# Causal mask added by VectorE during the read-out of the scores, instead of by four mask matmuls per image

## The chip, the cores and the metric

One core of a Trainium2 chip runs the whole program in one launch. A core has five engines that run their own instruction streams side by side: TensorE (PE, matmuls into PSUM), VectorE (DVE), ScalarE (ACT), GpSimd (POOL) and SyncE (SP, which issues the DMAs here). They wait for one another through semaphores. The metric is the device time of the launch in microseconds; lower is better.

## What is computed

The program is one small transformer block in three phases: a tokenizer that builds 64 images of 65 tokens with 512 channels, causal attention over each image, and a feed-forward part with experts. The change touches attention alone, which the reference computes as follows (16 heads of width 32, `s` is 65):

```python
Q, K, V = (proj(Wq, bq), proj(Wk, bk), proj(Wv, bv))
scores = jnp.einsum('bhqd,bhkd->bhqk', Q, K) / scale
causal = jnp.triu(jnp.ones((s, s), dtype=bool), k=1)
scores = jnp.where(causal[None, None], -jnp.inf, scores)
attn = jax.nn.softmax(scores, axis=-1)
ctx = jnp.einsum('bhqk,bhkd->bhqd', attn, V)
...
out = jnp.einsum('bsd,ed->bse', ctx, Wo) + bo
```

It is preceded by a layer norm of the tokens and its result is added to them.

## The kernel before

`attention_phase` takes four images at a time, a *quad*; there are 16 quads. `quad` on each engine is one quad's program. Quads 0, 13, 14 and 15 are written out, quads 1 to 12 run as a loop of six turns with two quads each (`run_quads`, L605).

**The softmax path of one image** (index `b` in the quad). PE writes the scores of all 16 heads into four PSUM banks, `SCORES` to `SCORES + 3`, 65 rows (queries) by 4 heads x 65 keys each. It does so in two sets of four matmuls: first L907, identity (`eye_bf`) times the mask (`causal`, 0 or -1e30), which starts the accumulation, and then L910, queries times the keys of four heads laid out block by block (`k_diag`), which adds to it. In the f32 format a matmul of the source shows as two in the trace. GpSimd builds `k_diag` (L681) once the scores of the image before are done. VectorE reads the four banks twice: the maximum per row and head (L802, into `top`) and the subtraction of it (L804, into `probs` in SBUF). ScalarE takes the exponential in place (L724). VectorE sums it (L808). PE transposes `probs` in sixteen small matmuls (L917) into the same four banks; ScalarE and VectorE copy two banks each to `probs_t` (L727, L810). PE multiplies with the values (L928, the *context matmuls*), and VectorE divides by the sums (L823, L827).

**The work beside it.** So that PE has something to do while the softmax runs, the projections of the next quad and the output of the last one are cut into *units* and laid between these steps by a table, `SLOTS` (L560 to L574). Per image there are four *projection units* ("heavy": twelve matmuls of 128x260, L870) and four *turning units* ("light": four transposes). Five of them stand between the scores and the transposes of `probs`, in the order heavy, light, heavy, light, heavy; three (light, heavy, light) stand between the transposes and the context matmuls. Which ones they are gives four kinds of image, called here by the index in the quad:

- kind A (`b` = 0): v projections of the next quad, and `ct`, turning of the contexts of the last quad (copied as `c_hi` by ScalarE and as `c_lo` by VectorE, L745)
- kind B (`b` = 1): output projection `wo` of the last quad, and `vt`, turning of v (copied as `v_rows` by VectorE, L747)
- kind C (`b` = 2): k projections, and `ot`, turning of the output (added into `resid` by VectorE, L752)
- kind D (`b` = 3): q projections, and `xt`, turning of the normed rows of the quad after the next (copied as `b_x_hi` by ScalarE and `b_x_lo` by VectorE, L745)

In the first quad there is no last quad, and in the last two there are no next ones; their units are missing.

**The banks.** The units share three PSUM banks, `WORK` to `WORK + 2`, in turn: each takes the one that has rested longest, the bank of the unit three before it, and PE waits until that unit has been copied. So the third heavy unit of an image waits for the copies of its first light unit. VectorE's program has the copies of the first two light units right behind the subtraction L804:

```python
nc.vector.tensor_tensor(probs[:], scores, top[:].unsqueeze(3).broadcast_to([S, KT, G, S]),
                        ALU.subtract).then_inc(s_shift, 1)
fill(units(f"A{b}", q, prev, nxt, nxt2), par)
dve.wait_ge(s_exp, count(q, b, QB))
nc.vector.tensor_reduce(sums[:], probs[:], AX.X, ALU.add).then_inc(s_sums, 1)
```

ScalarE's program has the copies of the first three units, as far as they are its own, ahead of the exponential.

## Time and profile before

| what | value |
|---|---|
| median of three runs | 3411.17 us (3409.68 to 3412.08) |
| span of the profiled execution, first to last instruction | 3408.7 us |
| PE busy in it | 3262.8 us (96%) |
| PE weight loads | 3071.7 us (90%) |
| VectorE busy | 1762.2 us (52%) |
| ScalarE busy | 973.1 us (29%) |
| GpSimd busy | 198.7 us (6%) |
| attention phase, from the first to the last maximum (L802) | 511.2 to 1308.3 us |
| L907, mask matmuls | 256 of them, 41.9 us busy |
| L802, maximum / L804, subtraction | 64 each, 1.24 us each |

The runs of the table are launches timed as a whole; the profiled execution is one more, and all durations below come from it. Its span leaves out the little that lies before the first and behind the last instruction. PE's matmuls are pipelined: the next one starts before the one before it has ended, so what a group of matmuls costs PE's line is read from start to start, not from its duration. An idle time in brackets stands behind a row, with what ended it. The granted clock of PE is given as a share of 2.4 GHz; 0.50 is 1.2 GHz.

### The profile page before, as it was taken

How to read it: one execution, taken by the hardware profiler on the slowest of the kernel's cores; microseconds unless marked ns; L12 is line 12 of the kernel's file. 1: busy time of each engine (PE TensorE's matmuls, PEld its weight loads, DVE VectorE, ACT ScalarE, POOL GpSimd, SP SyncE). 2: the span in 40 equal slices, each digit the busy share in tenths (PEclk: the TensorE clock that was granted, in tenths of full speed). 3: DMA queues.
4: the chain of work that ended last, by engine and by line, in shares of the span. 5: the costliest groups of instructions: out<-in, count | busy, mean ns of one | idle time of the engine just before them, and what ended most of it. 6: DMA issues, size and time to landing. Idle time of an engine off the chain costs nothing.

```text
span 3408.7 us, 77596 instructions
## 1 busy us (share of the span) xinstructions
PE 3262.8 (96%) x33844; PEld 3071.7 (90%) x33844; DVE 1762.2 (52%) x3413; ACT 973.1 (29%) x1909; POOL 198.7 (6%) x137
## 2 busy tenths in 40 slices
PE   7999979999999996999999999999999999999999
PEld 6889857888888885999999999999999999999999
DVE  5655535676667763744444444444444444444443
ACT  4444422333333331422222222222222222222222
POOL 1101001111111110000000000000000000000000
PEclk9999988999999996999999999999999999999999
DMA  1210120111111112200000000000000000000000
GB/s 52 56 47 23 32 58 14 52 41 37 52 43 35 51 39 57 99 12 17 17 17 7 17 12 17 17 14 9 17 12 17 17 11 13 17 12 17 17 7 11
DMA packets 40379, 94.34 MB, mean 28 GB/s; under 512 B 3660, under 2 KB 4493, under 8 KB 39021
## 3 DMA queue, kind: packets, MB, share of 16 engines
q1 hardware_dynamic: 40045, 89.02, 9.5%
q8 instruction: 316, 5.18, 0.6%
q14 instruction: 18, 0.15, 0.0%
HBM read 63.58 MB, written 25.56 MB: 26 GB/s over the span
## 4 chain that ended last, share of the span: by engine, by line
PE 57%; DVE 1%; issue 1%; ACT 0%; DMA 0%; SPq 0%; POOL 0%; DVEq 0%; POOLq 0%
PE ps_ffn L1381 19%; PE ps_ffn L1382 18%; PE ps_ffn L1383 18%; DVE f_rest_lo L1227 1%; PE ps_ffn L1490 1%; PE ps_ffn L1440 0%; PE ps_ffn L1480 0%; PE ps_ffn L1453 0%; PE ps_ffn L1452 0%; PE ps_ffn L1451 0%; DVE f_y L1314 0%; ACT f_y_hi L1168 0%; DVE f_gate L1307 0%; DMA f_select<-in_select 0%; DVE f_y_lo L1316 0%
## 5 line engine op out<-in xcount | busy, mean ns | idle before, releaser
L1381 PE MATMUL ps_ffn<-f_x_hi,arena 128*128 128x208 f16 x1600 | 405.7, 254 | 35.4 <-issue 34.9
L1382 PE MATMUL ps_ffn<-f_x_lo,arena 128*128 128x208 f16 x1600 | 405.7, 254 | 0.0
L1383 PE MATMUL ps_ffn<-f_x_hi,arena 128*128 128x208 f16 x1600 | 405.6, 254 | 0.0
L1168 ACT ACTIVATE f_y_hi<-f_y 128x416 f16<-128x416 f32 x280 | 153.9, 550 | 670.1 <-DVE f_y L1314 670.1
L1381 PE MATMUL ps_ffn<-f_am_hi,arena 128*128 128x208 f16 x1280 | 323.7, 253 | 0.9 <-DVE f_am_lo L1300 0.9
L1382 PE MATMUL ps_ffn<-f_am_lo,arena 128*128 128x208 f16 x1280 | 323.7, 253 | 0.0
L1383 PE MATMUL ps_ffn<-f_am_hi,arena 128*128 128x208 f16 x1280 | 323.6, 253 | 0.0
L1314 DVE SCALAR_TENSOR_TENSOR f_y<-ps_ffn,f_gate 128x416 f32<-128x416 f32 x280 | 165.7, 592 | 301.1 <-PE ps_ffn L1383 238.6
L1307 DVE TENSOR_TENSOR f_gate<-f_gate,f_weight 128x416 f32<-128x416 f32 x280 | 165.0, 589 | 256.9 <-ACT f_gate L1165 253.8
L1381 PE MATMUL ps_ffn<-f_sum_hi,f_rest_hi 128*128 128x208 f16 x1120 | 283.1, 253 | 0.0
L1383 PE MATMUL ps_ffn<-f_sum_hi,f_rest_lo 128*128 128x208 f16 x1120 | 282.9, 253 | 0.0
L1382 PE MATMUL ps_ffn<-f_sum_lo,f_rest_hi 128*128 128x208 f16 x1120 | 282.8, 253 | 0.0
L1316 DVE TENSOR_TENSOR f_y_lo<-f_y,f_y_hi 128x416 f16<-128x416 f32 x280 | 166.0, 593 | 172.4 <-ACT f_y_hi L1168 172.4
L1381 PE MATMUL ps_ffn<-f_x_hi,f_rest_hi 128*128 128x208 f16 x960 | 242.5, 253 | 1.1 <-ACT f_gate L1165 1.1
L1383 PE MATMUL ps_ffn<-f_am_hi,f_rest_lo 128*128 128x208 f16 x960 | 242.5, 253 | 0.0
L1382 PE MATMUL ps_ffn<-f_am_lo,f_rest_hi 128*128 128x208 f16 x960 | 242.5, 253 | 0.0
L1382 PE MATMUL ps_ffn<-f_x_lo,f_rest_hi 128*128 128x208 f16 x960 | 242.5, 253 | 0.0
L1381 PE MATMUL ps_ffn<-f_am_hi,f_rest_hi 128*128 128x208 f16 x960 | 242.5, 253 | 0.0
L1383 PE MATMUL ps_ffn<-f_x_hi,f_rest_lo 128*128 128x208 f16 x960 | 242.5, 253 | 0.0
L1165 ACT ACTIVATE f_gate<-ps_ffn 128x416 f32<-128x416 f32 x280 | 143.2, 511 | 324.9 <-PE ps_ffn L1383 322.5
L870 PE MATMUL ps_attn<-b_x_hi,attn_hi 128*128 128x260 f16 x768 | 214.4, 279 | 1.1 <-DVE b_x_lo L745 1.1
L870 PE MATMUL ps_attn<-b_x_hi,attn_lo 128*128 128x260 f16 x768 | 213.0, 277 | 0.0
(231 smaller groups left out, 8181.9 us busy)
## 6 DMA issues: line engine op xcount, KB each, us to landing
f_stage<-in_w_ffn SPq DMA_DIRECT2D x20, 448.0 KB, 4.4
b_rows<-tokens SPq DMA_DIRECT2D x16, 520.0 KB
resid<-tokens SPq DMA_DIRECT2D x16, 520.0 KB
mixed<-resid SPq DMA_DIRECT2D x16, 520.0 KB
f_rows<-mixed SPq DMA_DIRECT2D x20, 416.0 KB
f_resid<-mixed SPq DMA_DIRECT2D x20, 416.0 KB
out<-f_resid SPq DMA_DIRECT2D x20, 416.0 KB
b_stage<-in_w_ffn SPq DMA_DIRECT2D x16, 513.0 KB, 3.8
```

The source lines that it names most:

```text
L870: last = mm(out[:, 0:T], a[:, m, k, j * P:(j + 1) * P], x[:, k], start=k == 0 and i == 0, stop=k == KT - 1 and i == 2)
L1165: cp(gate[:], bank(2 * par), ACT.Silu, scale=W_UNSCALE).then_inc(S["silu"], 1)
L1168: cp(y_hi[:, par, slot], src, ACT.Copy).then_inc(S["yhi"], 1)
L1227: stt(lo, stage[:, c % STAGES, 0:width], W_SCALE, hi, ALU.mult, ALU.subtract).then_inc(S["wlo"], 1)
L1307: tt(gate[:], gate[:], weight[:, slot].unsqueeze(1).broadcast_to([P, 2, T]), ALU.mult).then_inc(S["scaled"], 1)
L1314: stt(dst, bank(2 * par + 1), W_UNSCALE, gate[:], ALU.mult, ALU.mult).then_inc(S["y"], 1)
L1316: tt(y_lo[:, par, slot], dst, y_hi[:, par, slot], ALU.subtract).then_inc(S["ylo"], 1)
L1381: mm(out_ap, hi, x, start=start, stop=False, skip_group_check=skip)
L1382: mm(out_ap, hi, xl, start=False, stop=False, skip_group_check=skip)
L1383: return mm(out_ap, lo, x, start=False, stop=stop, skip_group_check=skip)
L1490: last = nc.tensor.transpose(ps[0:TR, DOWN + u, k * P:(k + 1) * P], o_t[:, k, u * TR:(u + 1) * TR], eye32[:])
```

## The change

The four mask matmuls and their identity are gone, with the DMA that loads the identity. The score matmuls start the accumulation themselves. VectorE adds `causal`, repeated over the four banks, while it reads the scores out of PSUM into `probs`; the maximum is taken from `probs` in SBUF, and the subtraction works in place in SBUF. A semaphore, `b_scores_masked`, orders the addition before the maximum. In the changed kernel the lines are L802 (addition), L804 (maximum) and L806 (subtraction); two lines are added in VectorE's part and the numbers below it shift.

```diff
@@ VectorE, per image
                         dve.wait_ge(s_scores, count(q, b, QB))
                         scores = ps[0:S, SCORES:SCORES + KT, 0:G * S].rearrange("p t (g k) -> p t g k", g=G)
-                        nc.vector.tensor_reduce(top[:], scores, AX.X, ALU.max).then_inc(s_top, 1)
+                        hidden = causal[:].rearrange("p (g k) -> p g k", g=G).unsqueeze(1).broadcast_to([S, KT, G, S])
+                        nc.vector.tensor_tensor(probs[:], scores, hidden, ALU.add).then_inc(s_masked, 1)
+                        dve.wait_ge(s_masked, count(q, b, QB))
+                        nc.vector.tensor_reduce(top[:], probs[:], AX.X, ALU.max).then_inc(s_top, 1)
                         dve.wait_ge(s_top, count(q, b, QB))
-                        nc.vector.tensor_tensor(probs[:], scores, top[:].unsqueeze(3).broadcast_to([S, KT, G, S]),
+                        nc.vector.tensor_tensor(probs[:], probs[:], top[:].unsqueeze(3).broadcast_to([S, KT, G, S]),
                                                 ALU.subtract).then_inc(s_shift, 1)
@@ PE, per image
-                        for t in range(KT):
-                            mm(ps[0:S, SCORES + t, 0:G * S], eye_bf[:], causal[:], start=True, stop=False)
                         pe.wait_ge(s_diag, count(q, b, QB))
                         for t in range(KT):
                             last = mm(ps[0:S, SCORES + t, 0:G * S], q_t[:, par, t, b * S:(b + 1) * S],
-                                      k_diag[:, t].rearrange("p g k -> p (g k)"), start=False, stop=True)
+                                      k_diag[:, t].rearrange("p g k -> p (g k)"), start=True, stop=True)
                         last.then_inc(s_scores, 1)
@@ SyncE, once
-                sp.dma_start(eye_bf[:], eye_bf_d).then_inc(s_const, 16)
```

VectorE in an image of kind B, before:

```order
L802 TENSOR_REDUCE top<-ps_attn 65x16 [waits b_scores]
L804 TENSOR_TENSOR probs<-ps_attn,top 65x1040 [waits b_maxima]
L747 COPY v_rows<-ps_attn 65x512 [waits b_vt_products] x2
L808 TENSOR_REDUCE sums<-probs 65x16 [waits b_exponentials]
L810 COPY probs_t<-ps_attn 65x520 [waits b_probs_turned]
```

and in the changed kernel:

```order
L802 TENSOR_TENSOR probs<-ps_attn,causal 65x1040 [waits b_scores]
L804 TENSOR_REDUCE top<-probs 65x16 [waits b_scores_masked]
L806 TENSOR_TENSOR probs<-probs,top 65x1040 [waits b_maxima]
L746 COPY v_rows<-ps_attn 65x512 [waits b_vt_products] x2
L810 TENSOR_REDUCE sums<-probs 65x16 [waits b_exponentials]
```

One instruction more stands ahead of the two copies of `v_rows`, and nothing else moves.

PE in the same image, from the context matmuls of the image before to the first projection unit, before:

```order
L928 MATMUL ps_attn<-v_rows,probs_t 65x32 x15
L907 MATMUL ps_attn<-causal,b_eye_bf 65x260 [waits b_probs_t_dve,b_probs_t_act]
L907 MATMUL ps_attn<-causal,b_eye_bf 65x260 x3
L908 REGISTER_ALU
L910 MATMUL ps_attn<-k_diag,q_t 65x260 [waits b_key_blocks]
L910 MATMUL ps_attn<-k_diag,q_t 65x260 x3
```

and in the changed kernel:

```order
L928 MATMUL ps_attn<-v_rows,probs_t 65x32 x15
L908 REGISTER_ALU [waits b_probs_t_dve,b_probs_t_act]
L910 MATMUL ps_attn<-k_diag,q_t 65x260 [waits b_key_blocks]
L910 MATMUL ps_attn<-k_diag,q_t 65x260 x3
L872 MATMUL ps_attn<-c_hi,attn_hi 128x260 [waits b_ct_copied_D,b_ct_copied_A]
```

The score matmuls follow the context matmuls directly. Further on in the same image, the same in both kernels (here the changed one), the second light unit and the start of the third heavy one:

```order
L878 MATMUL ps_attn<-b_eye,v_t 65x128 [waits b_wo_copied_A]
L878 MATMUL ps_attn<-b_eye,v_t 65x128 x3
L872 MATMUL ps_attn<-c_hi,attn_hi 128x260 [waits b_vt_copied_D]
L872 MATMUL ps_attn<-c_lo,attn_hi 128x260
L872 MATMUL ps_attn<-c_hi,attn_lo 128x260
```

The wait for `b_vt_copied_D` is the one for VectorE's copy of the first light unit. In kinds A, C and D the third heavy unit waits in the same place for the copies of ct, ot and xt.

## Rows read from the trace of the kernel before

**Rows 1.** Page, part 1: busy us (share of the span) xinstructions, of PE's matmuls.
```profile
PE 3262.8 (96%) x33844; PEld 3071.7 (90%) x33844; DVE 1762.2 (52%) x3413; ACT 973.1 (29%) x1909; POOL 198.7 (6%) x137
```

**Rows 2.** Timeline of PE, one kind B image: start us, us, engine, line, operation.
```profile
829.65 0.61 PE L907 MATMUL ps_attn<-causal,b_eye_bf 65*65 65x260 bf16 x4
830.10 1.92 PE L910 MATMUL ps_attn<-k_diag,q_t 128*65 128x260 f32 x8
831.86 0.27 PE L870 MATMUL ps_attn<-c_hi,attn_hi 128*128 128x260 f16 x1
...
834.96 0.60 PE L876 MATMUL ps_attn<-b_eye,v_t 128*65 128x128 f32 x4
835.40 0.27 PE L870 MATMUL ps_attn<-c_hi,attn_hi 128*128 128x260 f16 x1
...
836.73 1.11 PE L917 MATMUL ps_attn<-b_eye,probs 65*65 65x65 f32 x16
```

**Rows 3.** Timeline of VectorE, the same image.
```profile
832.06 1.24 DVE L802 TENSOR_REDUCE top<-ps_attn 65x16 f32<-65x1040 f32 x1 [0.97 <-PE ps_attn L910]
833.33 1.24 DVE L804 TENSOR_TENSOR probs<-ps_attn,top 65x1040 f32<-65x1040 f32 x1
834.49 0.68 DVE L747 COPY v_rows<-ps_attn 65x512 f32<-65x512 f32 x1
...
836.63 1.23 DVE L808 TENSOR_REDUCE sums<-probs 65x16 f32<-65x1040 f32 x1 [0.34 <-ACT probs L724]
```

**Rows 4.** Timeline of ScalarE, the same image.
```profile
835.54 1.06 ACT L724 ACTIVATE probs<-probs 65x1040 f32<-65x1040 f32 x1
```

**Rows 5.** Timeline of all engines, kind A image just before.
```profile
822.99 0.42 DVE L745 TENSOR_TENSOR c_lo<-ps_attn,c_hi 128x260 f16<-128x260 f32 x1
...
823.55 0.27 PE L870 MATMUL ps_attn<-b_x_hi,attn_hi 128*128 128x260 f16 x1
...
824.77 0.27 PE L870 MATMUL ps_attn<-b_x_hi,attn_lo 128*128 128x260 f16 x1
...
824.96 0.27 PE L917 MATMUL ps_attn<-b_eye,probs 65*65 65x65 f32 x1
```

**Rows 6.** Timeline of all engines, end of the kind D image before that.
```profile
815.46 0.41 DVE L745 TENSOR_TENSOR b_x_lo<-ps_attn,b_x_hi 128x260 f16<-128x260 f32 x1
815.51 0.27 PE L870 MATMUL ps_attn<-b_x_hi,attn_lo 128*128 128x260 f16 x1
...
816.02 0.43 PE L852 MATMUL ps_attn<-b_eye,b_normed 65*128 65x65 f32 x4 [0.23 <-DVE b_x_lo L745]
```

**Rows 7.** Timeline of GpSimd, the kind B image.
```profile
832.10 1.92 POOL L681 TENSOR_TENSOR k_diag<-k_t,own_head 128x1040 f32<-128x1040 f32 x1 [9.58 <-PE ps_attn L910]
```

**Rows 8.** Timeline in the tokenizer, and one line's instructions (ns min/median/max).
```profile
50.72 0.69 DVE L274 TENSOR_TENSOR corr<-ps_tok,two_eye 128x512 f32<-128x512 f32 x1 [1.31 <-PE ps_tok L412]
...
50.92 1.90 POOL L132 TENSOR_TENSOR minus_back<-raw,signed_dt 128x1024 f32<-128x1024 f32 x1 [50.46 <-PE ps_tok L412]
51.44 1.93 DVE L344 TENSOR_SCALAR read_t<-read_t 64x1024 f32<-64x1024 f32 x1
...
L344 DVE TENSOR_SCALAR read_t<-read_t x4: 691/1950/1975, 51.4 to 380.2; 64x1024 f32<-64x1024 f32 x4
```

**Rows 9.** One line's instructions, VectorE pass with two SBUF inputs (ns min/median/max).
```profile
L819 DVE SCALAR_TENSOR_TENSOR arena<-b_stage,arena x16: 1212/1218/1219, 567.2 to 1314.7; 128x1026 f32 x12, 128x1026 f16<-128x1026 f32 x4
```

**Rows 10.** Waits (who for whom: us, times, longest), and one from the first quad.
```profile
PE ps_attn L917 <- ACT probs L724: 18.7, 8, 3.7
...
PE ps_attn L907 <- issue: 14.3, 5, 3.1
...
516.68 1.16 PE L917 MATMUL ps_attn<-b_eye,probs 65*65 65x65 f32 x16 [1.52 <-ACT probs L724]
```

**Rows 11.** Window (PE, PEld, DVE, ACT, POOL busy, PEclk, DMA), and matmuls at a loop turn.
```profile
518.00:520.00 2.00, 2.00 (x11) 1.39 (x10) 1.92 (x4) 0.48 (x1) 0.00 (x0) 0.50 0.03 8
...
869.27 3.58 PE L910 MATMUL ps_attn<-k_diag,q_t 128*65 128x260 f32 x8
```

More of the change, by code:

```diff
@@ L460, in attention_phase @@
 def attention_phase(nc, attn_pair, ffn_w, ffn_pair, biases, consts, tokens, mixed):
-    eye32_d, eye_bf_d, causal_d, own_head_d = consts
+    eye32_d, causal_d, own_head_d = consts
     IMAGES, S, D = tokens.shape
@@ L491, in attention_phase @@
         own_head = sb("own_head", [P, G], F32)
-        eye_bf = sb("b_eye_bf", [S, S], BF16)
         causal = sb("causal", [S, KT * S], BF16)
@@ L536, in attention_phase @@
         s_moments = sem("b_moments")
+        s_masked = sem("b_scores_masked")
         s_top = sem("b_maxima")
@@ L666, in _ @@
                 pool.wait_ge(s_ones, 1)
-                pool.wait_ge(s_const, 80)
+                pool.wait_ge(s_const, 64)
                 def root(n):
@@ L714, in prologue @@
                 def prologue():
-                    act.wait_ge(s_const, 80)
+                    act.wait_ge(s_const, 64)
                     fill(whole(START[:1]), 0, True)
@@ L890, in prologue @@
                 def prologue():
-                    pe.wait_ge(s_const, 80)
+                    pe.wait_ge(s_const, 64)
                     fill(whole(START), 1, True)
@@ L1550, in build @@
 def build(nc, spectra, kry_b, readout, log_dt, cls_rows, eye32, eye16, two_eye, half_eye, ones16, ones32,
-          w_attn, b_attn, eye_bf, causal, own_head,
+          w_attn, b_attn, causal, own_head,
           w_ffn, iota, select, out):
@@ L1562, in build @@
                             (eye32, eye16, two_eye, half_eye, ones16, ones32), tokens)
-            attention_phase(nc, attn_pair, w_ffn, ffn_pair, b_attn, (eye32, eye_bf, causal, own_head), tokens, mixed)
+            attention_phase(nc, attn_pair, w_ffn, ffn_pair, b_attn, (eye32, causal, own_head), tokens, mixed)
         expert_phase(nc, w_ffn, ffn_pair, (eye32, iota, select), mixed.rearrange("b s d -> (b s) d"),
@@ L1616 @@
         "b_attn": np.stack([b.reshape(4, 128).T for b in ab], 1),
-        "eye_bf": np.eye(65).astype(ml_dtypes.bfloat16),
         "causal": np.tile(mask, (1, 4)),
```

## Prediction, written before the changed kernel was run

> **What bounds the kernel now.** I read the busy shares first: TensorE (PE) is busy 3262.8 us of the 3408.7 us span [rows 1], VectorE about half. A share of busy time says nothing of one stage, so the second view is the timeline of one image of the attention stage, engine by engine [rows 2 to 4]; it is the second image of a quad in the middle of the loop. PE runs there without a gap: four mask matmuls at 829.65, four score matmuls at 830.10, three projection units with two small turning units between them from 831.86, the sixteen transposes of the probabilities at 836.73 [rows 2]. Four images, the kinds A to D in order, make a quad; their pattern repeats 13 to 14 times. PE bounds the stage, and what I ask of each edit is whether PE gets it back as time or as a wait.
>
> The third thing to see is how little slack VectorE has. PE's third projection unit starts at 835.40 [rows 2]. It writes the PSUM bank that the first turning unit used, so it waits for VectorE's copy of that unit (the wait on the vt, ct, ot or xt copies in the orders above). That copy starts at 834.49 and takes 0.68 [rows 3], done at 835.17. How long PE needs after such a copy is seen in rows 6: a copy from 815.46 for 0.41 ends at 815.87, PE goes on at 816.02, so 0.15. The bank is free for PE at 835.32, 0.08 before it is wanted. In kind A the copy runs from 822.99 for 0.42, free at 823.56, and the unit starts at 823.55 [rows 5]: slack nothing. The copy stands in VectorE's program behind the maximum and the subtraction of the scores, just where the new instruction goes.
>
> **What the change removes.** Four mask matmuls per image: 829.65 to 830.10, start to start, is 0.45 us of PE [rows 2]. They stand on PE's own line, with nothing to cover them, so all of it counts, 64 times, wherever PE runs at full clock. The bound below is 0.40 (the first score matmul may show a part of its weight load), above 0.61, the group's whole duration; start to start is what PE's line gives, so 0.45. The DMA of the small identity goes too, once, beside other loads: nothing. Nothing on GpSimd moves: its key blocks still wait for the scores of the image before.
>
> **What it adds.** One VectorE pass of 65x1040 from PSUM and SBUF to SBUF per image, the same shape and sources as today's subtraction. Two dependent passes start 1.27 us apart (832.06 and 833.33 [rows 3]). The maximum moves to SBUF: the sum of the probabilities is such a reduction, 1.23 against 1.24 [rows 3]. The subtraction gets two SBUF inputs; the nearest row is 1.22 for 1026 elements [rows 9]. Each is thus 0.01 cheaper at most. From the start of the first pass to the start of the copy it was 2.43 us (832.06 to 834.49); it will be 1.27 + 1.26 + 1.15 = 3.68, which is 1.25 later. Bounds: 1.0, if both SBUF passes turned out a tenth cheaper, and 1.3.
>
> The Trainium skill (VectorE: DVE Perf Modes, section on the TRN2 errata) gives a vector pass 58 cycles of fixed cost from SBUF and 120 from PSUM. By that, an estimate, the two moved passes would save 0.13 us an image, some 7 us in all; the rows just named show 0.01, and the sum goes by them.
>
> **Kind B and C (28 images).** The bank that PE wants comes 1.25 later, slack 0.08, so the third projection unit starts 1.17 late. Does the softmax wait swallow that? The exponential began at 835.54 [rows 4] after ScalarE's own copies; the subtraction will now end at 832.06 + 1.27 + 1.26 + 1.24 = 835.83, the exponential (1.06) at about 836.9, before PE reaches its transposes at 836.73 + 1.17 = 837.90. So the exponential is covered by the new wait and adds nothing. Everything behind the transposes hangs on PE and shifts with it. Net 1.17 - 0.45 = **+0.72 each**, 28 x 0.72 = 20.2.
>
> **Kind A (14 images).** The bank comes 1.25 later, slack nothing. In exchange a small wait before the transposes goes: PE was through at 824.77 + 0.11 and began them at 824.96, 0.08 [rows 5]. 1.25 - 0.08 - 0.45 = +0.72. Behind two of the loop's turns PE runs a good part of the image at the lower clock, where its own matmuls are late (3.58 for 1.92 [rows 11, 2]) and the bank is nearly free in time; there I take -0.2. 12 x 0.72 - 0.4 = 8.2.
>
> **Kind D (13 images).** As A, but a wait behind goes as well: the last turning unit waits for VectorE, wanted at 815.51 + 0.11 = 815.62 and started at 816.02, 0.40 [rows 6]. VectorE's share of that chain starts from the exponential, which shifts only 0.5, ScalarE's share shifts with PE, so a part returns: between 0 and 0.40, I take 0.25. 0.72 - 0.25 = +0.47, 13 x 0.47 = 6.1.
>
> **The edges (9 images of the first quad and the last two).** Neighbouring quads are missing there, and PE waits for the exponential: 8 waits, 18.7 us [rows 10]. In four of them only projection units stand before the transposes, and ScalarE copies the third before it can start the exponential (a wait of 1.52, as at 516.68 [rows 10]); three units of 1.33 (835.40 to 836.73 [rows 2]) and that copy end some 4.4 us behind the first unit's start, the subtraction 832.06 + 2.51 - 831.86 = 2.7 behind it, so 1.7 is to spare, the new pass hides, and the mask comes back: 4 x -0.45 = -1.8. In the other four, up to 3.7 long, the exponential starts as soon as the subtraction ends: 4 x (1.25 - 0.45) = +3.2. The ninth runs partly at the lower clock: 0.
>
> **Sum.** 20.2 + 8.2 + 6.1 - 1.8 + 3.2 = +35.9 us on the profiled 3408.7, 3444.6. The median of the runs, 3411.17, is 2.5 above that span, and I carry the 2.5 over: **3447 us**, 1.05% slower. The tokenizer before and the expert stage behind are untouched. The five waits of PE at the loop's turn, 14.3 us [rows 10], are waits for issue and stay.
>
> **Rivals.**
> *The port.* GpSimd's key blocks start at 832.10 for 1.92 [rows 7], until 834.02; the new subtraction starts at 834.59, 0.57 behind. That matters because the trace shows VectorE shut out: a scaling in SBUF, 0.69 alone, takes 1.93 to 1.98 when it meets a GpSimd pass, ending half a microsecond behind its end [rows 8]. If the new addition (PSUM and SBUF) held GpSimd up to its own end at 833.3, the key blocks would end at 835.3 and the subtraction would start 0.7 late: 59 images x 0.7 = +41, 3488. Against it: a pass of just that kind (corr from ps_tok and two_eye, 50.72 for 0.69) runs into a GpSimd pass begun at 50.92, and both take their plain times, 0.69 and 1.90 [rows 8]. Chance 0.06. The Trainium skill (SBUF — State Buffer, Who interferes with whom) says that a VectorE instruction with two SBUF inputs and a GpSimd instruction that reads SBUF block each other, whichever starts second, and one with a single SBUF input does not. By that rule, too, only the subtraction is exposed, and it decides nothing as long as the 0.57 stands.
>
> *The clock.* PE now idles about 1.2 us in most images. Behind the wait of 1.52 at 516.68 its clock was at 0.50, the 1.2 GHz level [rows 10, 11]; and eight score matmuls take 3.58 instead of 1.92 at that level [rows 2, 11], 1.7 us. If every third of the 55 images drew such a stretch: 18 x 1.7 = +30, 3477. Against it: the new idle time lies between two dense projection units, where the old waits had the thin transposes right behind them. Chance 0.12.
>
> *The bank does not bite* (the other side). It would need PE to start its third unit before VectorE's copy, so that only the exponential counts. The exponential ends 3.77 + 0.03 + 1.06 behind the first pass, at 836.92 for kind B, PE's transposes start at 836.97 instead of 836.73: +0.24 - 0.45 = -0.21 for B and C, and +0.51 - 0.45 = +0.06 for A and D. 28 x -0.21 + 27 x 0.06 + 1.4 at the edges = -2.9, 3408: no change, and with cheaper SBUF passes a little below. It decides from a slack of 1.2 us at the bank; the rows show 0 to 0.08. Chance 0.06.
>
> **How the numbers follow.** The forecast has 0.74, its own span 3438 to 3456 (mask 0.40 to 0.5, the added start 1.15 to 1.3, kind D 0 to 0.40). Clock 0.12, port 0.06, no bite 0.06; 0.02 stays for a pass that is much cheaper from SBUF. The range is 3433 to 3470: it takes in the lighter half of the clock case and leaves out the port and the other side. A run of this kernel can be told from no change from about 0.2%, 7 us. Slower by more: 0.91; within: 0.05; faster by more: 0.04.
>
> **What would show it.** Right: in the second image PE waits about 1.2 us before its third projection unit, put down to VectorE's copy of v_rows (c_lo, resid and b_x_lo in the others); no wait before the transposes in the middle of the loop; score matmuls right behind the context matmuls; an image of kinds A to C 0.7 us longer. Wrong: the subtraction longer than 1.3 us or the key blocks later (port); granted clock of 0.50 in the middle of a quad (clock); no wait at the third unit (bank).

## The result, and the profile after

| | before | after |
|---|---|---|
| median of the runs of this comparison | 3411.62 us (3409.68 to 3413.48) | 3445.53 us (3442.55 to 3447.26) |
| span of the profiled execution | 3408.7 us | 3440.6 us |
| PE busy | 3262.8 us | 3234.9 us |
| VectorE busy | 1762.2 us | 1838.5 us |

The ratio of after to before is 1.0097, with a 95% interval of 1.0082 to 1.0111: the changed kernel is 1% slower. PE is busy for 28 us less, and the program takes 32 us longer. The page of after, its span and the row that answers to [rows 1]:

```profile
span 3440.6 us, 77156 instructions
PE 3234.9 (94%) x33588; PEld 3043.6 (88%) x33588; DVE 1838.5 (53%) x3477; ACT 981.8 (29%) x1909; POOL 198.3 (6%) x137
```

The timeline of PE in after, for the kind B image of the same quad as in [rows 2] (start us, duration us, engine, line, operation; in brackets the idle time before it and what ended it):

```profile
841.66 0.27 PE L872 MATMUL ps_attn<-c_hi,attn_hi 128*128 128x260 f16 x1
...
844.76 0.60 PE L878 MATMUL ps_attn<-b_eye,v_t 128*65 128x128 f32 x4
...
846.29 0.28 PE L872 MATMUL ps_attn<-c_hi,attn_hi 128*128 128x260 f16 x1 [0.93 <-DVE v_rows L746]
...
847.64 1.11 PE L917 MATMUL ps_attn<-b_eye,probs 65*65 65x65 f32 x16
```

The gap that [rows 2] does not have stands before the third projection unit. That unit followed the second turning unit by 0.44 before (834.96 to 835.40) and follows it by 1.53 now (844.76 to 846.29), so it starts 1.09 late. The bracket gives 0.93, because it counts from the modelled end of the matmul before. The transposes (L917) follow with no wait.

VectorE in the same image, in after; compare [rows 3]:

```profile
841.86 1.24 DVE L802 TENSOR_TENSOR probs<-ps_attn,causal 65x1040 f32<-65x1040 f32 x1 [0.55 <-PE ps_attn L910]
843.13 1.23 DVE L804 TENSOR_REDUCE top<-probs 65x16 f32<-65x1040 f32 x1
844.40 1.24 DVE L806 TENSOR_TENSOR probs<-probs,top 65x1040 f32<-65x1040 f32 x1
845.56 1.28 DVE L746 COPY v_rows<-ps_attn 65x512 f32<-65x512 f32 x2
```

From the first pass to the copy it is 3.70 (841.86 to 845.56), where it was 2.43: the third pass costs 1.27. PE goes on 0.73 behind the copy's start (845.56 to 846.29). The wait for the scores ahead of the first pass fell from 0.97 [rows 3] to 0.55, by 0.42: that is what the mask matmuls are worth on PE's line.

PE's waits in after (who for whom: us in total, times, longest):

```profile
PE ps_attn L917 <- ACT probs L723: 23.7, 8, 5.0
...
PE ps_attn L910 <- issue: 17.1, 5, 3.8
PE ps_attn L872 <- DVE b_x_lo L744: 16.1, 15, 1.1
...
PE ps_attn L872 <- DVE c_lo L744: 16.0, 15, 1.1
...
PE ps_attn L872 <- DVE v_rows L746: 13.1, 14, 0.9
PE ps_attn L872 <- DVE resid L751: 13.0, 14, 0.9
```

The four L872 rows are the new wait, one row for each kind of turning unit, nearly once per image: 58.2 us in all, of which 56 are new (the kernel before has two such waits, 1.1 for b_x_lo and 1.1 for c_lo). The first two rows answer to [rows 10]: the eight waits for the exponential grew from 18.7 to 23.7, the longest from 3.7 to 5.0, and the five waits for issue at the loop's turns from 14.3 to 17.1.

A measure finer than the whole is the time from the first VectorE pass of one image to that of the next. In the loop it repeats to a few hundredths, so it is used from here on (us, each the start of L802 minus the start of the one before; before and after have 14, 14, 14 and 8 such intervals, and five more at the turns):

| | A | B | C | D | the five turns, total |
|---|---|---|---|---|---|
| before | 11.50 (one of 11.9, two of 12.4) | 12.10 | 12.09 | 11.92 | 83.99 |
| after | 12.22 | 12.78 | 12.78 | 12.42 | 88.07 |
| difference | +0.72 | +0.68 | +0.69 | +0.50 | +4.1 |

The rows of after behind it, one quad (VectorE's timeline, first passes of B, C, D and the next A):

```profile
841.86 1.24 DVE L802 TENSOR_TENSOR probs<-ps_attn,causal 65x1040 f32<-65x1040 f32 x1 [0.55 <-PE ps_attn L910]
854.64 1.24 DVE L802 TENSOR_TENSOR probs<-ps_attn,causal 65x1040 f32<-65x1040 f32 x1
867.43 1.24 DVE L802 TENSOR_TENSOR probs<-ps_attn,causal 65x1040 f32<-65x1040 f32 x1 [0.26 <-PE ps_attn L910]
884.45 1.24 DVE L802 TENSOR_TENSOR probs<-ps_attn,causal 65x1040 f32<-65x1040 f32 x1 [5.32 <-PE ps_attn L910]
```

12.78 and 12.79 for B and C, and 17.02 over a turn. The first and the last of these passes lie 797.15 us apart before and 827.25 after: 30.1 of the 31.9 us are inside the attention phase. By kinds they are 7.8 (A), 19.2 (B and C), 8.1 (D with the turns) and -5.1 (first and last two quads).

### The profile page after: what moved, and what is told of

Read it like the earlier page. It is cut to its first block, busy times and chain, and to the rows that moved or that the text cites. A ratio compares the mean times of both kernels' runs of the same rounds, so it can differ in the third digit from the quotient of the medians.

```text
span 3440.6 us, 77156 instructions
## 1 busy us (share of the span) xinstructions
PE 3234.9 (94%) x33588; PEld 3043.6 (88%) x33588; DVE 1838.5 (53%) x3477; ACT 981.8 (29%) x1909; POOL 198.3 (6%) x137
## 4 chain that ended last, share of the span: by engine, by line
PE 57%; DVE 1%; issue 1%; ACT 0%; DMA 0%; SPq 0%; POOL 0%; DVEq 0%; POOLq 0%
PE ps_ffn L1381 18%; PE ps_ffn L1382 18%; PE ps_ffn L1383 18%; DVE f_rest_lo L1227 1%; PE ps_ffn L1490 1%; PE ps_ffn L1440 0%; PE ps_ffn L1480 0%; PE ps_ffn L1453 0%; PE ps_ffn L1452 0%; PE ps_ffn L1451 0%; DVE f_y L1314 0%; ACT f_y_hi L1168 0%; DVE f_gate L1307 0%; DVE f_y_lo L1316 0%; DMA f_select<-in_select 0%
## 5 line engine op out<-in xcount | busy, mean ns | idle before, releaser
L872 PE MATMUL ps_attn<-b_x_hi,attn_hi 128*128 128x260 f16 x768 | 214.5, 279 | 44.1 <-DVE b_x_lo L744 16.1
L872 PE MATMUL ps_attn<-b_x_hi,attn_lo 128*128 128x260 f16 x768 | 212.8, 277 | 0.0
```

The source lines that it names most:

```text
L872: last = mm(out[:, 0:T], a[:, m, k, j * P:(j + 1) * P], x[:, k], start=k == 0 and i == 0, stop=k == KT - 1 and i == 2)
```

## Experiments

The theory on trial: the change is two independent parts, a saving on PE's line (the mask) and a delay of the copy that frees PE's next bank (the pass), and they add. Rivals: the mask's time does not come back, because other waits take it up; the exponential, not the bank, is what is late; the new pass collides with GpSimd. Each kernel was compared with the kernel before on the same chip, and its ratio is to that one. The first four shared seven runs of it, median 3408.9 us.

### The mask matmuls taken out, nothing put in their place

The causal mask is left out of the computation here.

```diff
-                        for t in range(KT):
-                            mm(ps[0:S, SCORES + t, 0:G * S], eye_bf[:], causal[:], start=True, stop=False)
...
-                                      k_diag[:, t].rearrange("p g k -> p (g k)"), start=False, stop=True)
+                                      k_diag[:, t].rearrange("p g k -> p (g k)"), start=True, stop=True)
```

> The kernel before without its four mask matmuls, and nothing in their place: the causal mask is left out of the computation. This prices the first term of the sum alone. Theory (the mask matmuls stand on PE's own line): 0.45 us an image comes back, nothing at the five loop turns where PE waits for issue, so 59 x 0.45 = 26.6 us, 3385 us, and images of kinds A to C of 11.05 and 11.65 us instead of 11.5 and 12.1. Rival (VectorE's copy for the bank holds PE already, so PE's saved time turns into a wait): 3405 or more.

Measured: 3380.45 us, ratio 0.9908 (0.9891 to 0.9925), span 3382.8. The intervals are 11.08 (two of 11.8, one of 12.3), 11.68, 11.68 and 11.50, each 0.42 shorter than before (A, B, C, D in this order, here and below). From VectorE's timeline, the first pass of the kind B image, whose wait fell from 0.97 to 0.55 here too, and PE's two waits of [rows 10]:

```profile
820.17 1.24 DVE L802 TENSOR_REDUCE top<-ps_attn 65x16 f32<-65x1040 f32 x1 [0.55 <-PE ps_attn L908]
```

```profile
PE ps_attn L915 <- ACT probs L724: 18.6, 8, 3.7
PE ps_attn L908 <- issue: 17.2, 5, 3.7
```

The mask's matmuls come back in full in the middle of the loop, so no wait swallows them there. The waits for issue at the five turns grew from 14.3 to 17.2 with nothing changed but the mask: there most of it does not come back, and the five turns together are only 0.3 shorter than before.

### The pass added, the mask matmuls kept

```diff
-                        nc.vector.tensor_reduce(top[:], scores, AX.X, ALU.max).then_inc(s_top, 1)
+                        nc.vector.tensor_tensor(probs[:], scores, hidden, ALU.add).then_inc(s_masked, 1)
+                        dve.wait_ge(s_masked, count(q, b, QB))
+                        nc.vector.tensor_reduce(top[:], probs[:], AX.X, ALU.max).then_inc(s_top, 1)
                         dve.wait_ge(s_top, count(q, b, QB))
-                        nc.vector.tensor_tensor(probs[:], scores, top[:].unsqueeze(3).broadcast_to([S, KT, G, S]),
+                        nc.vector.tensor_tensor(probs[:], probs[:], top[:].unsqueeze(3).broadcast_to([S, KT, G, S]),
```

> The kernel before, mask matmuls kept, with VectorE's added pass and the maximum and subtraction in SBUF besides. This prices the second term alone. Theory (the pass lies in front of the copy that frees the bank for PE's third projection unit): 1.09 us in each image of kinds B and C, 1.17 in A, about 0.9 in D, about 1.25 in four edge images, 14 x 1.17 + 28 x 1.09 + 13 x 0.9 + 5 = 64 us, 3475 us; with the first experiment it adds up to the change (3411 - 27 + 64 = 3448). Rival (the two parts of the change interact, the pass is dear only because the mask is gone): well below 3465.

Measured: 3478.06 us, ratio 1.0197 (1.0176 to 1.0217), span 3480.2. The intervals are 12.64, 13.20, 13.20 and 12.83, longer than before by 1.14, 1.10, 1.11 and 0.91. PE's waits for the third unit:

```profile
PE ps_attn L874 <- DVE b_x_lo L746: 16.5, 15, 1.1
...
PE ps_attn L874 <- DVE c_lo L746: 14.4, 14, 1.1
...
PE ps_attn L874 <- DVE v_rows L748: 13.1, 14, 0.9
PE ps_attn L874 <- DVE resid L753: 13.0, 14, 0.9
```

They are those of after: the wait belongs to the pass and has nothing to do with the mask. The parts add to a hundredth or two: A -0.42 + 1.14 = +0.72, B and C -0.42 + 1.10 = +0.68, D -0.42 + 0.91 = +0.49, against +0.72, +0.68 and +0.50 in the change itself.

They add like this inside the loop's turns only. From the first to the last pass the two experiments give -27.9 and +65.6 against before, 37.7 together, where the change has 30.1. The difference lies in the first quad (-4.7 and +3.1, against -4.6), the last two (-2.4 and +7.7, against -0.5) and the five turns (-0.3 and +2.9, against +4.1), where the granted clock changes. The ratios of the whole runs, 0.9908, 1.0197 and 1.0097, add within their intervals.

### The copy that frees the bank put ahead of the subtraction

Of the changed kernel, one thing moved: VectorE copies the first turning unit between the maximum and the subtraction.

```diff
                         nc.vector.tensor_reduce(top[:], probs[:], AX.X, ALU.max).then_inc(s_top, 1)
+                        copied = [u for u in units(f"A{b}", q, prev, nxt, nxt2) if "D" in KINDS[u[0]]]
+                        fill(copied[:1], par)
                         dve.wait_ge(s_top, count(q, b, QB))
...
-                        fill(units(f"A{b}", q, prev, nxt, nxt2), par)
+                        fill(copied[1:], par)
```

> The changed kernel with VectorE's copy of the first turning unit moved ahead of the subtraction, nothing else. Bank theory: the copy starts 2.74 us behind PE's first unit, the bank is free at 3.47, before PE wants it at 3.54, so the wait of 0.93 at the third unit is gone; but the subtraction and with it the exponential come 0.6 (B, C) or 0.35 (A, D) later, and PE waits for the exponential instead, 0.87 later than in the kernel before. Net +0.43 an image against before, where the change has +0.7 and +0.5: 3434 us. Rival (VectorE's total work or any wait on VectorE sets the time, its order does not matter): 3445.

Measured: 3425.74 us, ratio 1.0048 (1.0031 to 1.0065), span 3425.9. The intervals are 11.82 (one of 12.7), 12.46, 12.46 and 12.24: +0.32, +0.36, +0.37 and +0.32 over before. In the kind B image, PE's transposes, and then VectorE:

```profile
837.70 1.16 PE L919 MATMUL ps_attn<-b_eye,probs 65*65 65x65 f32 x16 [0.57 <-ACT probs L723]
```

```profile
832.29 1.24 DVE L802 TENSOR_TENSOR probs<-ps_attn,causal 65x1040 f32<-65x1040 f32 x1 [0.55 <-PE ps_attn L912]
833.56 1.23 DVE L804 TENSOR_REDUCE top<-probs 65x16 f32<-65x1040 f32 x1
834.71 0.68 DVE L746 COPY v_rows<-ps_attn 65x512 f32<-65x512 f32 x1
835.31 1.23 DVE L808 TENSOR_TENSOR probs<-probs,top 65x1040 f32<-65x1040 f32 x1
```

PE's wait for the exponential in this kernel:

```profile
PE ps_attn L919 <- ACT probs L723: 57.9, 64, 5.0
```

The waits at the bank are gone, and with them some 17 us (ratio 1.0048 against 1.0097), 16 of them in the intervals and turns of the loop: so the bank was what cost them. Now the second limit shows: the transposes wait for the exponential in all 64 images (8 before). From the first pass to the transposes it is 5.41 us (832.29 to 837.70), against 4.67 before (832.06 to 836.73 [rows 3, 2]): +0.74, less 0.42 for the mask, is the +0.32 of kinds A and D, and 0.04 under the +0.36 of B. I had expected +0.43: the mechanism held, the chain was priced a tenth too long, which is 5 of the 8 us by which the run came out below the expectation. The rest lies outside the phase, whose first pass starts at 507.86 here and at 511.19 in the kernel before. So three passes cannot be hidden in this schedule by moving the copy alone.

### The second turning unit behind the third projection unit, in kinds B and C

```diff
             order = [x for j in range(4) for x in ((heavy, of, j), (light, light_of, j))]
+            if b in (1, 2):
+                order[3], order[4] = order[4], order[3]
```

The third projection unit then takes the bank of the first one, which is free early, and it is the second turning unit, just ahead of the transposes, that takes the bank of the first turning unit. PE gets a whole projection unit of cover for VectorE's copy.

> The changed kernel with PE's second turning unit and third projection unit exchanged in kinds B and C, so that the projection unit takes a bank that ScalarE freed long before and the turning unit takes the one VectorE frees late. Bank theory: kind C loses its wait, only the exponential (ready 5.1 us behind the first unit, PE at 5.07) counts: -0.2 against the kernel before instead of +0.69. Kind B also loses that wait, but its last turning unit then waits about 0.5 for a copy: +0.35 instead of +0.69. 14 x -0.89 + 14 x -0.35 = -17: 3428 us, A and D as in the changed kernel. Rival (the exponential or VectorE's load is what PE waits for): 3445.

Measured: 3423.18 us, ratio 1.0050 (1.0033 to 1.0067), span 3420.4. The intervals are 12.22, 12.55, 11.99 and 12.41: A and D as in the changed kernel, C shorter than in it by 0.79 (0.89 expected), B by 0.23 (0.35 expected). In kind B the third projection unit waits no more, and the second turning unit starts at 835.46, just 0.73 behind the copy that frees its bank (834.73), with no idle time shown. What is left is the wait that the expectation named (about 0.5), 0.34 long, at the last turning unit, behind the transposes (835.97). In kinds B and D of all these kernels that unit takes the bank of the third turning unit, and not, like the others, that of the unit three before it; VectorE begins its copy of that one at 838.51, 0.73 before (timeline of PE, then its waits):

```profile
839.24 0.65 PE L880 MATMUL ps_attn<-b_eye,v_t 128*65 128x128 f32 x4 [0.34 <-DVE v_rows L748]
```

```profile
PE ps_attn L874 <- DVE c_lo L746: 15.0, 14, 1.1
...
PE ps_attn L880 <- DVE v_rows L748: 9.6, 16, 4.0
```

Only the two kinds whose order was changed got faster, and kind C is now 0.10 faster than before the change. This is the bank shown from PE's side, without touching VectorE's program. The 5 us that the run stands below the expected 3428 are not its doing: from the first to the last pass it takes 812.6 us, 14.6 less than the changed kernel, which is what the intervals give (14 x 0.23 + 14 x 0.79 = 14.3), while the span is 20.2 shorter. The rest lies ahead of the phase (2.8) and behind it (2.7), where the two kernels are the same.

### The pass with two SBUF inputs put in second place

This and the next kernel shared another seven runs of the kernel before, median 3410.11 us. Here VectorE adds the mask, subtracts at once the maxima of the image before (zeros in the first image, set once at the start), and takes the maximum last. In exact arithmetic the softmax is the same whichever value is subtracted from a row; the passes and their sizes are those of the changed kernel.

```diff
-                        nc.vector.tensor_reduce(top[:], probs[:], AX.X, ALU.max).then_inc(s_top, 1)
-                        dve.wait_ge(s_top, count(q, b, QB))
                         nc.vector.tensor_tensor(probs[:], probs[:], top[:].unsqueeze(3).broadcast_to([S, KT, G, S]),
-                                                ALU.subtract).then_inc(s_shift, 1)
+                                                ALU.subtract).then_inc(s_top, 1)
+                        dve.wait_ge(s_top, count(q, b, QB))
+                        nc.vector.tensor_reduce(top[:], probs[:], AX.X, ALU.max).then_inc(s_shift, 1)
```

> The changed kernel with the same three VectorE passes in another order: addition, subtraction, maximum. The subtraction uses the maxima of the image before (in exact arithmetic the softmax is the same with any of them), the exponential waits for the third pass as now. So only the place of the pass with two SBUF inputs changes: it now starts 1.47 us behind PE's first unit, while GpSimd builds its key blocks from 0.24 to 2.17. Port theory (such a pass is held until GpSimd's pass ends; the change escaped it by 0.6 us of distance): the subtraction lasts about 1.95 instead of 1.24, 59 images x 0.7 = +41 us on the changed kernel, 3486 us. Rival (no such hold, the order of the passes is free): subtraction 1.24, 3445 us. A third possibility, GpSimd is slowed instead: key blocks longer than 1.93, time 3445.

Measured: 3483.57 us, ratio 1.0216 (1.0198 to 1.0234), span 3478.8. The intervals are 12.77, 13.33, 13.48 and 13.05, longer than in the changed kernel by 0.55, 0.55, 0.70 and 0.63. VectorE and GpSimd in a kind B image, and the subtraction over all 64 images (busy us, mean ns of one):

```profile
850.12 1.24 DVE L803 TENSOR_TENSOR probs<-ps_attn,causal 65x1040 f32<-65x1040 f32 x1 [0.55 <-PE ps_attn L911]
851.39 1.79 DVE L805 TENSOR_TENSOR probs<-probs,top 65x1040 f32<-65x1040 f32 x1
853.21 1.23 DVE L808 TENSOR_REDUCE top<-probs 65x16 f32<-65x1040 f32 x1
```

```profile
850.16 1.92 POOL L680 TENSOR_TENSOR k_diag<-k_t,own_head 128x1040 f32<-128x1040 f32 x1 [10.85 <-PE ps_attn L911]
```

```profile
L805 DVE TENSOR_TENSOR probs<-probs,top 65x1040 f32<-65x1040 f32 x64 | 117.3, 1832 | 2.2
```

The same pass in the last image of all, where no image follows and GpSimd builds no key blocks beside it:

```profile
1375.18 1.24 DVE L805 TENSOR_TENSOR probs<-probs,top 65x1040 f32<-65x1040 f32 x1
```

The subtraction starts while GpSimd builds its key blocks (850.16 to 852.08) and takes 1.79 instead of 1.24 (1.95 was expected), ending 1.10 behind GpSimd. In kinds C and D of the same quad, where the two passes lie a little differently, it takes 1.94 and 1.87 and again ends 1.09 and 1.10 behind GpSimd's end; in the last image, with no GpSimd pass beside it, it takes 1.24. So the overlap makes it long, and not its new place in the order. The addition overlaps the same GpSimd pass from its start, with one input in PSUM, and keeps its 1.24. That is the port of the prediction's rival, and it shows why that rival did not happen in the changed kernel: there the subtraction started 0.58 behind GpSimd's end (844.40 above, against 841.90 + 1.92 here, timeline of GpSimd in after).

```profile
841.90 1.92 POOL L680 TENSOR_TENSOR k_diag<-k_t,own_head 128x1040 f32<-128x1040 f32 x1 [10.29 <-PE ps_attn L910]
```

The Trainium skill (SBUF — State Buffer, Who interferes with whom) says that a VectorE instruction with two SBUF inputs contends with a GpSimd instruction that reads SBUF, and that one with at most one SBUF input does not, unless it runs in a two-port mode, which a scaling can enter. These rows agree for the first two; the scaling in SBUF of [rows 8], which the prediction saw held up, is of the excepted kind.

### The mask put behind the exponential, on GpSimd and in a copy

Neither PE nor the chain up to the exponential does anything for the mask here. The maximum is taken over all keys, hidden ones too; GpSimd multiplies the exponentials by a mask of 0 and 1 for the sums, VectorE multiplies by it in the copy of half of the turned probabilities that it makes anyway, and GpSimd multiplies the other half. GpSimd builds the key blocks one image ahead to have the time, and PE's context matmuls begin with the half that VectorE copies. VectorE takes the sums later, behind its copies. The diff below shows these parts of the edit.

```diff
+                        nc.gpsimd.tensor_tensor(probs_m[:], probs[:], seen[:].unsqueeze(1).unsqueeze(1).broadcast_to([S, KT, G, S]),
+                                                ALU.mult).then_inc(s_pm, 1)
+                        pool.wait_ge(s_pt_act, count(q, b, QB))
+                        nc.gpsimd.tensor_tensor(probs_t[:, 0:2], probs_t[:, 0:2],
+                                                seen_t[:].unsqueeze(1).unsqueeze(1).broadcast_to([S, 2, G, S]),
+                                                ALU.mult).then_inc(s_pt_pool, 1)
...
-                        nc.vector.tensor_copy(probs_t[:, 2:4], ps[0:S, SCORES + 2:SCORES + 4, 0:G * S]
-                                              .rearrange("p t (g k) -> p t g k", g=G)).then_inc(s_pt_dve, 1)
-                        fill(units(f"B{b}", q, prev, nxt, nxt2), par)
+                        nc.vector.tensor_tensor(probs_t[:, 2:4], scores[:, 2:4],
+                                                seen_t[:].unsqueeze(1).unsqueeze(1).broadcast_to([S, 2, G, S]),
+                                                ALU.mult).then_inc(s_pt_dve, 1)
...
+                        fill(copied[:1], par)
+                        dve.wait_ge(s_pm, count(q, b, QB))
+                        nc.vector.tensor_reduce(sums[:], probs_m[:], AX.X, ALU.add).then_inc(s_sums, 1)
...
-                        for t in range(KT):
-                            mm(ps[0:S, SCORES + t, 0:G * S], eye_bf[:], causal[:], start=True, stop=False)
...
-                        for h in range(HEADS):
+                        for h in [*range(HEADS // 2, HEADS), *range(HEADS // 2)]:
+                            if h == 0:
+                                pe.wait_ge(s_pt_pool, count(q, b, QB))
```

> A version meant to keep what the change gives back and not pay for it. No mask before the softmax; the maximum is taken over all keys. GpSimd, idle for most of an image, multiplies the exponentials by a 0/1 mask into a second buffer for the sums, and half of the turned probabilities in place; VectorE multiplies the other half while it copies it out of PSUM. VectorE has its two passes before the first unit's copy as in the kernel before, so the bank theory says no new wait: the mask's 0.42 us an image comes back as in the first experiment, 3385 us, up to 3392 if the later sums delay the next image's first pass in kind C. Rival (work moved behind the transposes is late for the context matmuls or for the next scores, GpSimd at 5 of 11.5 us holds VectorE at its port): PE waits before L928 or VectorE's passes longer than 1.24, 3411 or more.

Measured: 3386.32 us (3376.58 to 3388.88), ratio 0.9919 (0.9896 to 0.9942), span 3387.0: faster than the kernel before by 24 us and than the changed one by 59. The intervals are 11.08 (three of 12.0), 11.73, 11.63 and 11.27, about those of the first experiment. The groups of the added and changed passes (busy us, mean ns | idle before, releaser), and PE's only new wait:

```profile
L692 POOL TENSOR_TENSOR probs_m<-probs,seen 65x1040 f32<-65x1040 f32 x64 | 141.6, 2212 | 176.3 <-ACT probs L742 176.3
L826 DVE TENSOR_TENSOR probs_t<-ps_attn,seen_t 65x520 f32<-65x520 f32 x64 | 44.5, 696 | 82.6 <-PE ps_attn L936 82.6
L695 POOL TENSOR_TENSOR probs_t<-probs_t,seen_t 65x520 f32<-65x520 f32 x64 | 78.7, 1229 | 0.9 <-ACT probs_t L745 0.9
```

```profile
PE ps_attn L948 <- POOL probs_t L695: 1.4, 1, 1.4
```

GpSimd works 3.44 us more per image (2.21 + 1.23), almost three times what the added VectorE pass was, and PE waits for it once in the whole program, 1.4 us. VectorE's own passes over the scores keep their length (maximum 1235, subtraction 1237, sums 1223 ns on average), so GpSimd does not hold them up here. The size of the added work was not the trouble; its place was. One thing to know before this form is used elsewhere: the maximum includes hidden keys, so a row whose hidden scores are far above its visible ones would lose its exponentials to underflow, which cannot happen in the form before. That is argued from the code; no run here shows it.

## Why the prediction was right, step by step

The prediction gave 3447 us (+35.9 on the profiled span); the median is 3445.53, and the spans differ by +31.9, the medians by +33.9.

**The mask matmuls, 0.45 an image.** Measured 0.42, in the first experiment and in the wait ahead of the first pass, and all of it came back in the loop, except at its turns. It is inside the bounds given (0.40 to 0.61).

**The pass shifts the copy by 1.25.** Measured 1.27, from 3.70 less 2.43. The maximum takes as long from SBUF as from PSUM, and so does the subtraction (median 1236 ns in both kernels). Before the change the maximum from PSUM, and in the changed kernel the addition from PSUM and the maximum from SBUF (one line's instructions; ns min/median/max):

```profile
L802 DVE TENSOR_REDUCE top<-ps_attn x64: 1236/1237/1239, 511.2 to 1308.3; 65x16 f32<-65x1040 f32 x64
```

```profile
L802 DVE TENSOR_TENSOR probs<-ps_attn,causal x64: 1236/1237/1239, 512.1 to 1339.3; 65x1040 f32<-65x1040 f32 x64
...
L804 DVE TENSOR_REDUCE top<-probs x64: 1232/1232/1234, 513.3 to 1340.6; 65x16 f32<-65x1040 f32 x64
```

For the maximum, 1232 against 1237 ns is a gain of 5 ns. The Trainium skill (VectorE: DVE Perf Modes, section on the TRN2 errata) has 58 cycles of fixed cost from SBUF against 120 from PSUM, by which two moved passes should have saved 0.13 us an image; the rows do not show it at this size, and the prediction's sum, which went by the rows, is the one that held.

**Kinds B and C, +0.72 each, 20.2 in all.** Measured +0.68 and +0.69, 19.2 in all. The slack at the bank was mis-sized: I took the 0.15 that PE needs after a copy from [rows 6] and got 0.08, while PE in fact goes on 0.73 behind the start of a 0.68 copy. In [rows 3] that is 834.49 + 0.73 = 835.22, 0.18 before 835.40. So 1.27 - 0.18 = 1.09 of delay, less 0.42, is +0.67, as measured. That the softmax chain adds nothing in these images was right as well (no bracket before L917 at 847.64).

**Kind A, +0.72, 8.2 in all.** Measured +0.72 in the eleven images that are alike, and 7.8 in all. The two late images of before (12.44 and 12.38, against 12.22 after) were taken as -0.2 each and came out at -0.22 and -0.16; a third one (11.92), right behind the first quad, was not foreseen and gives +0.30. That the +0.72 is met exactly is in part luck: with the measured terms the prediction's own sum is 1.27 - 0.08 - 0.42 = 0.77, and where the last 0.05 comes back was not followed up.

**Kind D, +0.47, 6.1 in all.** Measured +0.50 in the eight images inside the loop's turn. The wait behind the last turning unit (3.3 us over 14 images before) is gone from the list of after, as assumed. But the total with the turns is 8.1: at a turn it costs 4.1 / 5 = 0.82. There the 0.42 of the mask hardly comes back, since PE waits for issue anyway: 17.1 against 14.3, and 17.2 in the first experiment. That these waits, 14.3 us, "are waits for issue and stay" is a step of the prediction that failed: they did not stay, and in the first experiment the growth took up all but 0.3 us of what the mask gave at the five turns.

**The edges, +1.4.** Measured -5.1, the largest error, 6.5 us. The waits for the exponential did what was foreseen: the eight together grew by 5.0, which is 4 x 1.25, and those of 1.52 stayed. What the prediction put at nothing is how the granted clock differs between two kernels outside the loop. Of the -5.1, -4.6 lie in the first quad, from its first pass to that of the next quad. Windows of before, of after, and of the experiment with mask and pass (length; busy us of PE, PEld, DVE, ACT, POOL with instructions; granted clock; DMA):

```profile
511.19:571.69 60.50, 53.62 (x418) 43.02 (x417) 31.03 (x49) 14.11 (x25) 8.74 (x5) 0.75 0.04 11
```

```profile
512.06:567.93 55.87, 47.72 (x402) 38.63 (x401) 35.81 (x53) 14.18 (x25) 8.74 (x5) 0.82 0.02 2
```

```profile
513.17:576.80 63.63, 55.78 (x418) 45.32 (x417) 35.98 (x52) 14.18 (x25) 8.72 (x5) 0.73 0.02 4
```

Two things are seen. The granted clock over the quad is 0.82 instead of 0.75, so PE spends less of it at 1.2 GHz. And where it is at 1.2 GHz (granted clock 0.50 from 535 to 540 us in both kernels) the mask is worth twice as much: VectorE's wait for the scores (before, then after, third image of the quad) falls by 0.81, where it fell by 0.42 at full clock:

```profile
541.19 1.24 DVE L802 TENSOR_REDUCE top<-ps_attn 65x16 f32<-65x1040 f32 x1 [3.58 <-PE ps_attn L910]
```

```profile
539.38 1.24 DVE L802 TENSOR_TENSOR probs<-ps_attn,causal 65x1040 f32<-65x1040 f32 x1 [2.77 <-PE ps_attn L910]
```

The first quad takes 60.5 and 63.6 us in the two kernels with mask matmuls, and 54.2 to 58.5 in the six without, whatever else they do. So some of the gain belongs to the mask, and some 4 us are a scatter that comes with where the low clock falls. All eight kernels have the same first wait of 1.52 us for the exponential in that quad. Behind it the granted clock fell to 0.50 in four of them, whose first quads take 57.6 to 63.6 us (before and the second experiment, and without mask matmuls the third and the sixth, 57.6 and 58.5), and stayed at 1.00 in the other four, with 54.2 to 55.9. What decides that is open. Before it is at 516.68 [rows 10], with the clock at 0.50 behind it [rows 11]; in after it is at 517.54:

```profile
518.00:520.00 2.00, 2.00 (x27) 1.85 (x26) 2.00 (x4) 0.60 (x1) 0.00 (x0) 1.00 0.00 0
```

**The rivals.** The port did not decide, by the 0.58 that was foreseen as 0.57; the fifth experiment shows that it is real and costs 33 us in the loop when that margin goes (14 x 0.55 + 14 x 0.55 + 14 x 0.70 + 13 x 0.63). The clock did not fall behind the new waits: in the windows 800 to 900 us of before and after it is 0.98 in both:

```profile
800.00:900.00 100.00, 96.64 (x995) 83.58 (x993) 69.88 (x112) 33.89 (x68) 17.48 (x10) 0.98 0.17 44
```

```profile
800.00:900.00 100.00, 89.93 (x919) 76.92 (x917) 75.45 (x115) 32.68 (x63) 17.42 (x10) 0.98 0.16 44
```

In the same 100 us PE is busy for 89.9 us instead of 96.6: it has become an engine that waits. (Of the 76 matmuls fewer, some 32 are the mask's own, four an image.) And the bank did bite; the third experiment shows what is left when it does not (+0.32 to +0.37, more than the -0.21 to +0.06 of that rival, since there the copy had to go into the softmax chain).

**The sum.** 20.2 + 8.2 + 6.1 + 1.4 = 35.9 predicted; 19.2 + 7.8 + 8.1 - 5.1 = 30.0 measured by kinds, 30.1 from first to last pass before rounding, and 1.8 before and behind these (the first pass itself starts 0.9 later). The total is closer than its parts deserve: kind D with the turns missed by +2.0 and the edges by -6.5. Of the 5.8 us that the phase falls short, 1.8 come back outside it and 2.0 because the medians differ by more than the profiled spans. That is luck; the mechanism in the middle of the loop is not.

## What to carry to other kernels

When work moves from a full engine to one that is half idle, do not look at the shares of busy time but at what stands behind it in the receiving engine's program: here one 1.24 us pass delayed a 0.68 us copy that frees the full engine's next bank, and cost 1.1 us to save 0.42. Before such a change, read for that copy how long before it is wanted it is done; that slack (0.18 here in kinds B and C, none in kind A) is all the room there is. If there is none, put the work where the full engine does not wait for it, as the last experiment did. Or change the order of the units so that a bank that is free early goes to the unit that wants one early: in the fourth experiment that took back 0.23 and 0.79 us an image in kinds B and C. It was not tried for kinds A and D, nor together with another remedy.

## What was unexpected of the hardware

- At the turn of the loop PE waits some 2.9 us for issue in the kernel before, and this wait swells when work in front of it is taken away: 14.3, 17.1 and 17.2 us over five turns. It was 13.2 in the experiment that added the pass and kept the mask, and 16.5 to 17.9 in the four others without mask matmuls. Matmuls saved there bring little: the mask's, taken out in the first experiment, brought 0.3 us over the five turns.
- Behind a wait of the same length (1.52 us) at the same place of the program the granted clock was 0.50 in four kernels and 1.00 in four others, and among those without mask matmuls that quad took 57.6 and 58.5 us in the first case and 54.2 to 55.9 in the second. A difference of that size in a stage with long waits is no evidence for an edit.
- The stages that no edit touched differ by a few us between profiled executions: the attention phase began at 507.9 to 513.2 us. The intervals inside the loop, which repeat to a few hundredths, told the parts apart where the whole time could not.
- A VectorE pass with both inputs in SBUF that starts 1.2 us into a 1.92 us GpSimd pass takes 1.79 us instead of 1.24, and ends 1.1 us behind GpSimd's end in each of the three kinds of image looked at; one with an input in PSUM, started together with it, takes its plain time, and GpSimd's own pass is not lengthened by either.
